# Half-precision products that nobody reads, placed on TensorE in the waits of a transformer tower's front

## The chip, the cores and the metric

The kernel runs on one core of a Trainium2 chip. Its time is device microseconds (us) of one launch over all 16 batches. TensorE (PE in the rows) multiplies, VectorE (DVE) and ScalarE (ACT) work element by element, GpSimd (POOL) issues indirect gathers, SyncE (SP) issues plain DMAs. The five run their own instruction streams and meet at semaphores.

## The reference, cut to what matters

A tower of four layers over x of 16 x 250 x 64; a window softmax makes 242 tokens of 64 channels of it. What matters here is the third feed-forward layer, which looks up rows of two tables by data-dependent indices.

```python
h = _L0_tok_ref(x, ...)                          # softmax over windows of 9
h = h + _L0_attn_ref(_layernorm(h), ...)         # attention
h = h + _L0_ffn_ref(_layernorm(h), ...)          # 64 experts, top 6, a 64x64 matrix each
h = h + _L1_attn_ref(_layernorm(h), ...)         # 16 heads of 4, linear attention
h = h + _L1_ffn_ref(_layernorm(h), ...)          # 8 experts, top 1, hidden 256
h = h + _L2_attn_ref(_layernorm(h), ...)         # causal attention with rotation
h = h + _L2_ffn_ref(_layernorm(h), ...)          # product keys, see below
h = h + _L3_attn_ref(_layernorm(h), ...)         # linear attention, 8 heads
h = h + _L3_ffn_ref(_layernorm(h), ...)          # the 120 highest tokens through an MLP

# in _L2_ffn_ref, per token and head (8 heads, 4096 rows each, 16 rows chosen):
kv_scores, indices = _pk(x, Wq_pk, pk_keys)
k = jnp.einsum('bnhk,bnhkd->bnhd', kv_scores, keys_table[ind])
v = jnp.einsum('bnhk,bnhkd->bnhd', kv_scores, values_table[ind])
# then causal attention of q over k, v within each head, and @ Wo
```

## The kernel before, in words

**Turns.** The kernel runs 19 turns, k = 0 to 18. In turn k, `front_tensor`, `front_vector` and `front_scalar` take batch k from the window softmax to the index search of the product keys (k < 16). In the same turn the table layer's attention runs for batch k-2 (`heads_tensor`), and the last two layers for batch k-3 (`back_tensor` and its like, cut into 18 slots that are put between the steps of the front, from turn 3 on). A turn is thus a front, about 130 us of short steps in which TensorE, VectorE and ScalarE hand one result around, and then a dense stretch of about 100 us in which VectorE searches the indices (`pick_vector`) while TensorE forms the last two heads of the table layer from the whole table (`dense_tensor`, lines 1464 to 1479).

**Gathers.** For the other six heads the rows come by indirect DMA: `gather_pool` issues 182 of them per batch (line 1147), 128 rows each, in 12 units of up to 16, into a buffer of 5 slots. It waits for the indices of the batch (the VectorE casts at lines 752 for batch 0 and 756 for the others), and for a unit's slot to be free, that is for the sum of the unit five before. `sum_rows` (lines 1168, 1174) multiplies a landed unit by its weights on TensorE and waits for its landing; `keep_sums` copies the sums out on ScalarE. `seen.due(n)` deals the units out over 21 places of a turn: in turn k the last units of batch k-2 are summed early in the front, then units 0 to 8 of batch k-1, five of them in the front and four in the dense stretch.

**Front steps that the prediction speaks of.** `ln_tensor` transposes a normalised y (line 422) and waits for ScalarE to copy it out. Then come: line 1047 and the attention (436, 461, 499); line 1056 and the first expert layer (1066, its products read by VectorE at 612 and 618); lines 1075 to 1090 of the linear attention; lines 1096, 1102, 1108 and 1110 of the second expert layer, read by VectorE at 716; lines 1117 and 1118, the second attention, and line 1131, the scores in which the index search begins. `placed_tensor` (line 1451) multiplies the one-hot matrices that VectorE makes at lines 1245 and 1248, at the head of a front. `turned_tensor` at the end of a turn transposes the indices (line 1567).

**Load of the half-precision constants.** `half_sb` holds 0/1 selection matrices in 16 bits; SP loads it at line 1674, and TensorE waits for it (`s_half`) only at the end of turn 0.

**Order.** Each engine's order is written out by hand in these functions; nothing reorders it. In turn 0 the front also folds weights (`fold_tensor`, chunks 0 to 7), the last of them just ahead of the first expert layer.

Of the kernel before, what the change touches and what calls it, by code (L numbers as in the profile page):

```python
# [84 lines left out]
class Count:  # L85


    def __init__(self):
        self.values, self.steps = {}, 0
        self.work, self.units, self.place = [], 0, 0  # L90
        self.heads, self.dense, self.back, self.of, self.items, self.points = False, False, False, 0, 0, 0

# [8 lines left out]
    def turn(self, k):  # L101
# [8 lines left out]
        self.back, self.of = k >= 3, k - 3  # L110
# [20 lines left out]
def tower(nc, x, xT, w64, w128, extra, lattice, pk_q, pk_k, rows, const, half, table, blocks, out):  # L131
# [12 lines left out]
    with ctx:  # L144
# [273 lines left out]
        def ln_tensor(pe, seen, src, units=0, parts=C):  # L418
            sum_rows(pe, seen, seen.due(units))
            pe.wait_ge(s_ln_y, seen(s_ln_y))  # L420
            for t in range(2):
                last = nc.tensor.transpose(ps[0][0:parts, tile(t)], src[:, t], K("ident")[:, 0:P])  # L422
            last.then_inc(s_ln_yT, 1)
            pe.wait_ge(s_yT_ready, seen(s_yT_ready))
# [63 lines left out]
        def att_tensor(pe, seen, q, k, val, causal, slots, fold=False):  # L488
            sims(pe, ps[1], q, k, causal).then_inc(s_att_sim, 1)
            back_tensor(pe, seen, slots[0])  # L490
            if fold:
                fold_tensor(pe, seen, range(1, 2))
            pe.wait_ge(s_att_exp, seen(s_att_exp))
            prs_T(pe, ps[2], 0, causal).then_inc(s_att_pT, 1)
            pe.wait_ge(s_att_pTc, seen(s_att_pTc))
# [13 lines left out]
        def fold_tensor(pe, seen, chunks):  # L509
# [11 lines left out]
            if 7 in chunks:  # L521
                pe.wait_ge(s_folded, seen(s_folded, 2))
                pe.wait_ge(s_others, 1)
# [481 lines left out]
        def front_tensor(pe, seen, b):  # L1005
            if b:
                pe.wait_ge(s_idx_ready, 2 * b)
                pe.wait_ge(s_wblk, b)
# [19 lines left out]
            for t in range(2):  # L1028
                for n in range(5):
# [3 lines left out]
                                            start=True, stop=True)  # L1033
            last.then_inc(s_tok_score, 1)
            if b == 0:
# [8 lines left out]
            ln_tensor(pe, seen, y, units=1)  # L1044
# [9 lines left out]
            ln_tensor(pe, seen, y2, units=1, parts=2 * C)  # L1054
# [6 lines left out]
            for n in range(16):  # L1061
                t, c = divmod(n, 8)
                if n >= 4:
                    pe.wait_ge(s_l0_prod, seen(s_l0_prod))
# [3 lines left out]
            seen(s_l0_prod, 4)  # L1068
            back_tensor(pe, seen, 5)
# [3 lines left out]
            ln_tensor(pe, seen, y, units=1)  # L1073
# [6 lines left out]
            back_tensor(pe, seen, 7)  # L1080
            pe.wait_ge(s_l1_kvn, seen(s_l1_kvn))
            for t in range(2):
                last = nc.tensor.matmul(ps[1][0:64, 0:64], kvn[:, t, 0:64], kvn[:, t, 64:128], start=t == 0, stop=t == 1)
            last.then_inc(s_l1_kv, 1)
            pe.wait_ge(s_l1_q, seen(s_l1_q, 2))
            pe.wait_ge(s_l1_m, seen(s_l1_m))
            nc.tensor.matmul(ps[1][0:64, 128:128 + T], m64[:, 0:64], qT[:, 0], start=True, stop=True).then_inc(s_l1_attT, 1)
            pe.wait_ge(s_l1_ret, seen(s_l1_ret))
            for t in range(2):
                last = nc.tensor.matmul(ps[3][0:P, C * t:C * t + C], qT[:, 1, tile(t)], W("l1_proj"), start=True, stop=True)  # L1090
            last.then_inc(s_l1_proj, 1)
            back_tensor(pe, seen, 9)
# [799 lines left out]
```

## Time and profile before

| | before |
|---|---|
| median of 3 runs | 3949.89 us (3946.77 to 3961.48) |
| time of the profiled execution | 3957.14 us |
| its span, first to last instruction | 3955.3 us |
| outside the span | 1.84 us |
| PE / DVE / POOL busy | 74% / 67% / 71% |
| ACT busy | 34% |
| mean granted TensorE clock | 0.73 of full speed |

The page's first part gives busy shares, its second the span in 40 slices with the clock that the throttle granted TensorE, its fourth the chain of work that ended last. The timeline rows read: start, length, engine, line, operation, result from operands, shape and count, and in brackets the idle time of the engine just before with what ended it.

### The profile page before, as it was taken

Reading aid. Unit: us, or ns where it says so; the run is one execution under the profiler, and the core shown is the slowest. Engines: PE = TensorE matmul, PEld = TensorE weight load, DVE = VectorE, ACT = ScalarE, POOL = GpSimd, SP = SyncE. Lnnn points to the kernel's source line nnn. Section 1 sums busy time; section 2 is a strip of 40 time slices with the busy share of each in tenths; the row PEclk is TensorE's granted clock in tenths of the full one; section 3 lists DMA queues with packets and bytes.
Section 4 is the critical chain, followed back from the end, with each engine's and each line's share of the span. In section 5 each row is a group of like instructions: output and inputs, shape, how many; then the busy total and the mean of one; then the engine's idle time right before and its main releaser. Section 6 shows DMA issues by size and latency. Waiting matters only on the chain.

```text
span 3955.3 us, 54188 instructions
## 1 busy us (share of the span) xinstructions
PE 2923.7 (74%) x16742; PEld 1735.7 (44%) x16742; DVE 2637.3 (67%) x12757; ACT 1362.6 (34%) x3554; POOL 2789.5 (71%) x2916
## 2 busy tenths in 40 slices
PE   5267678787778878787787878788777778777744
PEld 3133344453544435454453545445354444444533
DVE  4667657686776768677676867767686876767322
ACT  2122233333424333242433324243343424333422
POOL 0277677777777777777777777777777777777771
PEclk6568668696867869586786958668696877869855
DMA  3022223232322323232232323222232322223320
GB/s 83 14 60 84 63 69 86 55 95 60 86 69 70 86 53 94 60 86 69 70 85 54 95 60 86 68 70 85 53 95 60 86 70 74 75 58 90 86 54 10
DMA packets 123561, 279.33 MB, mean 71 GB/s; under 512 B 53676, under 2 KB 55724, under 8 KB 122886
## 3 DMA queue, kind: packets, MB, share of 16 engines
q0 software_dynamic: 93184, 191.03, 18.4%
q1 hardware_dynamic: 30086, 84.84, 6.7%
q8 instruction: 132, 2.16, 0.2%
q14 instruction: 159, 1.30, 0.1%
HBM read 274.68 MB, written 0.99 MB: 70 GB/s over the span
## 4 chain that ended last, share of the span: by engine, by line
PE 44%; DVE 40%; ACT 10%; issue 4%; POOL 2%; DMA 0%; SPq 0%; POOLq 0%; DVEq 0%; ACTq 0%
PE psum L1174 6%; PE psum L1479 4%; DVE lw L612 4%; DVE kvn L618 4%; DVE qT L1214 3%; PE psum L1108 2%; DVE cr L856 2%; DVE lw L808 2%; DVE kT L1214 2%; DVE i L804 2%; PE psum L461 2%; POOL rowbuf L1147 2%; DVE prT L1248 2%; DVE bv L851 2%; PE psum L1469 2%
## 5 line engine op out<-in xcount | busy, mean ns | idle before, releaser
L1147 POOL DMA_INDIRECT rowbuf<-table,idxT x2912 | 2789.3, 958 | 1081.5 <-issue 883.7
L1469 PE MATMUL psum<-ranks,half_sb 128*128 128x484 f16 x512 | 202.7, 396 | 259.7 <-DVE kT L1214 127.1
L1214 DVE SCALAR_TENSOR_TENSOR qT<-psum,actT 128x484 f32<-128x484 f32 x256 | 167.3, 653 | 212.3 <-ACT actT L1003 212.2
L1479 PE MATMUL psum<-qT,ring 128*128 128x242 f32 x1024 | 280.6, 400 | 0.0
L1479 PE MATMUL psum<-kT,ring 128*128 128x242 f32 x1024 | 264.9, 382 | 0.0
L1066 PE MATMUL psum<-latt,yT 64*121 64x512 f32 x512 | 220.3, 877 | 48.7 <-DVE lw L612 47.6
L1469 PEld LDWEIGHTS psum<-ranks,half_sb 128*128 128x128 f16 x512 | 50.6, 99 | 445.0 <-DVE qT L1214 253.6
L1003 ACT ACTIVATE sm<-psum 128x484 f32<-128x484 f32 x256 | 147.7, 577 | 249.9 <-PE psum L1465 249.9
L1174 PE MATMUL psum<-rowbuf,wmain 128*32 128x128 f32 x4608 | 212.7, 343 | 24.8 <-DMA rowbuf<-table,idxT 24.8
L1479 PEld LDWEIGHTS psum<-qT,ring 128*128 128x128 f32 x1024 | 219.9, 215 | 19.7 <-issue 2.2
L1464 PE MATMUL psum<-score_hi,half_sb 128*128 128x484 f16 x512 | 202.1, 395 | 31.2 <-ACT actT L1003 28.8
L1479 PEld LDWEIGHTS psum<-kT,ring 128*128 128x128 f32 x1024 | 200.1, 197 | 30.8 <-issue 4.6
L1003 ACT ACTIVATE actT<-psum 128x484 f32<-128x484 f32 x256 | 146.9, 574 | 184.1 <-PE psum L1465 183.9
L1465 PE MATMUL psum<-score_lo,half_sb 128*128 128x484 f16 x512 | 200.8, 392 | 0.0
L409 ACT ACTIVATE std<-mv,eps 121x2 f32<-121x2 f32 x112 | 33.0, 294 | 465.3 <-DVE mv L393 464.6
L1174 PEld LDWEIGHTS psum<-rowbuf,wmain 128*32 128x32 f32 x4608 | 154.9, 136 | 57.9 <-DMA rowbuf<-table,idxT 25.4
L1214 DVE SCALAR_TENSOR_TENSOR kT<-psum,sm 128x484 f32<-128x484 f32 x256 | 166.3, 649 | 14.6 <-ACT sm L1003 13.9
L612 DVE TENSOR_TENSOR lw<-psum,sc 121x512 f32<-121x512 f32 x256 | 159.6, 682 | 8.0 <-PE psum L1066 5.4
L422 PE MATMUL psum<-const_sb,y 121*64 121x121 f32 x192 | 59.5, 412 | 142.7 <-DVE y L403 142.5
L1066 PEld LDWEIGHTS psum<-latt,yT 64*121 64x121 f32 x512 | 90.8, 247 | 160.5 <-DVE lw L612 131.4
L618 DVE TENSOR_REDUCE kvn<-lw 121x32 f32<-121x2048 f32 x64 | 146.3, 2286 | 2.2
L1187 ACT ACTIVATE kvT<-psum 128x32 f32<-128x32 f32 (+2 forms) x224 | 43.4, 211 | 263.0 <-PE psum L1174 257.8
(365 smaller groups left out, 6374.7 us busy)
## 6 DMA issues: line engine op xcount, KB each, us to landing
ring<-blocks SPq DMA_DIRECT2D x128, 512.0 KB
rowbuf<-table,idxT POOLq DMA_INDIRECT x2912
xwin<-x SPq DMA_DIRECT2D x32, 272.2 KB
xT_sb<-xT SPq DMA_DIRECT2D x32, 62.5 KB
const_sb<-const SPq DMA_DIRECT2D x1, 1227.0 KB
half_sb<-half SPq DMA_DIRECT2D x1, 1182.0 KB, 21.4
rowbuf<-lattice SPq DMA_DIRECT2D x1, 1024.0 KB, 14.0
out<-h SPq DMA_DIRECT2D x16, 60.5 KB
```

Source lines behind the costliest of these rows:

```text
L461: last = nc.tensor.transpose(bank[0:P, slot(j, t):slot(j, t) + P], pr[:, i, t * T + j * P:t * T + (j + 1) * P], K("ident")[:, 0:P])
L612: nc.vector.tensor_tensor(lw[:, n % 4].rearrange("p (d e) -> p d e", d=8), ps[(0, 1, 2, 4)[n % 4]][0:P, :].rearrange("p (d e) -> p d e", d=8),
L618: nc.vector.tensor_reduce(kvn[:, t, 32 * (c // 4):32 * (c // 4) + 32], lw[:].rearrange("p b (d e) -> p (b d) e", d=8), AX.X, ALU.add).then ...
L1003: nc.scalar.activation(expd[j % 2], ps[4][:, 0:DENSE * T], ACT.Exp, scale=1.0 / SCALE).then_inc(s_d_exp, 1)
L1066: nc.tensor.matmul(ps[(0, 1, 2, 4)[n % 4]][0:P, :], yT2[own, tile(t)], latt[own, 512 * (c // 2):512 * (c // 2) + 512], start=True, stop=Tr ...
L1147: pool.indirect_dma_start(rowbuf[:, n % SLOTS, i], None, table, bass.IndirectOffsetOnAxis(ap=idxT[b % 2][:, at:at + 1], axis=0))\
L1174: last = nc.tensor.matmul(ps[7][32 * g:32 * g + 32, 0:128], weights_of(b, u * GROUP + i), rowbuf[:, (b * UNITS + u) % SLOTS, i], start=a == 0,
L1214: nc.vector.scalar_tensor_tensor(masked[j % 2], ps[5][:, 0:DENSE * T], 64.0, expd[j % 2], ALU.is_gt, ALU.mult)\
L1464: nc.tensor.matmul(ps[4][:, 0:DENSE * T], half_of("sel", 128 * j), score_hi[:], start=True, stop=False)
L1465: nc.tensor.matmul(ps[4][:, 0:DENSE * T], half_of("sel", 128 * j), score_lo[:], start=False, stop=True)\
L1469: nc.tensor.matmul(ps[5][:, 0:DENSE * T], half_of("sel", 128 * j), ranks[:], start=True, stop=True)\
L1479: last = nc.tensor.matmul(ps[6][:, h * T:h * T + T], ring[:, load % RING, n % LOAD, h], masked[j % 2][:, h * T:h * T + T], start=j == 0 an ...
```

## The change

TensorE gets a helper, `warm_tensor`, that issues n products of a 128 x 128 half-precision constant with 484 columns of another constant into a PSUM bank that is free at that place; nothing reads the result. It does so in turns 1 to 15, and in turn 0 from the end of the weight folding on, for which TensorE now waits there for the load of `half_sb`. The products stand ahead of waits in the front: 4 at its head, one after each of the 16 placed one-hot products, 2 and 3 at the window softmax, some ahead of each wait for a normalised y and 2 behind each transpose, 3 at each of two points inside the first expert layer (n of 8 and 12) and 22 behind it, and so on; 6 in `turned_tensor`. No step is moved or taken away.

```diff
+        self.warm = False
...
-        self.back, self.of = k >= 3, k - 3
+        self.back, self.of, self.warm = k >= 3, k - 3, 1 <= k < B
...
+        def warm_tensor(pe, seen, n, bank=4):
+
+            for _ in range(n if seen.warm else 0):
+                nc.tensor.matmul(ps[bank][:, 0:DENSE * T], half_of("sel"), half_of("sel", 0, DENSE * T), start=True, stop=True)
+
+        def ln_tensor(pe, seen, src, units=0, parts=C, warm=0, bank=4):
             sum_rows(pe, seen, seen.due(units))
+            warm_tensor(pe, seen, warm, bank)
             pe.wait_ge(s_ln_y, seen(s_ln_y))
...
             last.then_inc(s_ln_yT, 1)
+            warm_tensor(pe, seen, 2, bank)
             pe.wait_ge(s_yT_ready, seen(s_yT_ready))
...
             sims(pe, ps[1], q, k, causal).then_inc(s_att_sim, 1)
             back_tensor(pe, seen, slots[0])
+            warm_tensor(pe, seen, 3)
...
             prs_T(pe, ps[2], 0, causal).then_inc(s_att_pT, 1)
+            warm_tensor(pe, seen, 2)
...
             if 7 in chunks:
                 pe.wait_ge(s_folded, seen(s_folded, 2))
+                pe.wait_ge(s_half, 16)
+                seen.warm = True
                 pe.wait_ge(s_others, 1)
...
                 pe.wait_ge(s_idx_ready, 2 * b)
+                warm_tensor(pe, seen, 4, bank=2)
                 pe.wait_ge(s_wblk, b)
...
+                if t == 0 and seen.dense:
+                    warm_tensor(pe, seen, 2, bank=5)
             last.then_inc(s_tok_score, 1)
+            if seen.dense:
+                warm_tensor(pe, seen, 3, bank=5)
...
-            ln_tensor(pe, seen, y, units=1)
+            ln_tensor(pe, seen, y, units=1, warm=8)
...
-            ln_tensor(pe, seen, y2, units=1, parts=2 * C)
+            ln_tensor(pe, seen, y2, units=1, parts=2 * C, warm=8)
...
                 if n >= 4:
+                    if n in (8, 12):
+                        warm_tensor(pe, seen, 3, bank=3)
                     pe.wait_ge(s_l0_prod, seen(s_l0_prod))
...
             seen(s_l0_prod, 4)
+            warm_tensor(pe, seen, 22, bank=3)
             back_tensor(pe, seen, 5)
...
-            ln_tensor(pe, seen, y, units=1)
+            ln_tensor(pe, seen, y, units=1, warm=8, bank=3)
...
             back_tensor(pe, seen, 7)
+            warm_tensor(pe, seen, 9)
             pe.wait_ge(s_l1_kvn, seen(s_l1_kvn))
...
             last.then_inc(s_l1_kv, 1)
+            warm_tensor(pe, seen, 2)
...
+            warm_tensor(pe, seen, 2)
             pe.wait_ge(s_l1_ret, seen(s_l1_ret))
...
             last.then_inc(s_l1_proj, 1)
+            warm_tensor(pe, seen, 8)
             back_tensor(pe, seen, 9)
 
-            ln_tensor(pe, seen, y, units=1)
+            ln_tensor(pe, seen, y, units=1, warm=6)
...
-            ln_tensor(pe, seen, y, units=1)
+            ln_tensor(pe, seen, y, units=1, warm=14)
...
+            warm_tensor(pe, seen, 5)
             pe.wait_ge(s_l2_rope, seen(s_l2_rope))
...
-            ln_tensor(pe, seen, y2, units=1, parts=2 * C)
+            ln_tensor(pe, seen, y2, units=1, parts=2 * C, warm=4)
...
+            warm_tensor(pe, seen, 4)
             pe.wait_ge(s_pk_copied, seen(s_pk_copied, 2))
...
                                  start=n == 0, stop=n == 15).then_inc(s_placed, 1)
+                warm_tensor(pe, seen, 1, bank=5)
...
             last.then_inc(s_ranks_T, 1)
+            warm_tensor(pe, seen, 6, bank=3)
             pe.wait_ge(s_pk_wgt, seen(s_pk_wgt))
```

## Rows read from the trace of the kernel before

**Rows 1.** The page: busy time of the engines; the last chain's shares by engine.
```profile
PE 2923.7 (74%) x16742; PEld 1735.7 (44%) x16742; DVE 2637.3 (67%) x12757; ACT 1362.6 (34%) x3554; POOL 2789.5 (71%) x2916
...
PE 44%; DVE 40%; ACT 10%; issue 4%; POOL 2%; DMA 0%; SPq 0%; POOLq 0%; DVEq 0%; ACTq 0%
```

**Rows 2.** Waits of POOL: what for, us in total, times, the longest.
```profile
POOL rowbuf L1147 <- issue: 883.7, 2900, 0.3
...
POOL rowbuf L1147 <- DVE idxT L756: 25.3, 6, 13.6
```

**Rows 3.** Lines 1147 and 756: durations min/median/max in ns, first and last start.
```profile
L1147 POOL DMA_INDIRECT rowbuf<-table,idxT x2912: 940/945/1724, 171.3 to 3870.2; - x195
```
```profile
L756 DVE CAST idxT<-psum x15: 334/348/349, 413.0 to 3635.2; 128x182 uint32<-128x182 f32 x15
```

**Rows 4.** Timeline of POOL: a long gather, and the first of batch 6.
```profile
1552.75 1.72 POOL L1147 DMA_INDIRECT rowbuf<-table,idxT  x1 [0.30 <-issue]
...
1564.46 0.96 POOL L1147 DMA_INDIRECT rowbuf<-table,idxT  x1 [2.35 <-DVE idxT L756]
```

**Rows 5.** Timeline of PE, turn 0 and the last unit's sum; PE's wait for units.
```profile
62.40 2.91 PE L1066 MATMUL psum<-latt,yT 64*121 64x512 f32 x8 [1.93 <-DVE lw L612]
...
3872.72 1.70 PE L1174 MATMUL psum<-rowbuf,wtail 128*32 128x128 f32 x11 [4.38 <-DMA rowbuf<-table,idxT]
```
```profile
PE psum L1174 <- DMA rowbuf<-table,idxT: 46.4, 5, 12.7
```

**Rows 6.** Windows: length, then busy PE PEld DVE ACT POOL, PEclk, DMA share, GB/s.
```profile
82.00:97.00 15.00, 5.92 (x20) 3.31 (x20) 7.13 (x23) 4.93 (x9) 0.00 (x0) 0.50 0.00 0
97.00:113.00 16.00, 14.78 (x24) 5.73 (x24) 2.85 (x17) 4.57 (x6) 0.00 (x0) 0.50 0.00 0
113.00:140.00 27.00, 14.78 (x39) 6.60 (x39) 9.83 (x37) 7.52 (x16) 0.00 (x0) 0.50 0.00 1
```
```profile
1568.00:1698.00 130.00, 100.86 (x501) 54.60 (x501) 78.33 (x239) 39.71 (x92) 98.70 (x103) 0.60 0.22 58
1698.00:1799.60 101.60, 80.58 (x537) 52.70 (x537) 86.11 (x559) 43.83 (x125) 75.39 (x80) 0.93 0.32 93
```

**Rows 7.** Timeline of turn 0: second expert layer on PE, its last reader on DVE.
```profile
101.26 3.75 PE L1108 MATMUL psum<-w_sb,actT 128*121 128x512 f32 x4
```
```profile
112.79 0.69 DVE L716 TENSOR_TENSOR lw<-psum,sc 121x512 f32<-121x512 f32 x1 [5.00 <-PE psum L1110]
```

**Rows 8.** Lines 1110 and 1022: ns min/median/max over the whole span.
```profile
L1110 PE MATMUL psum<-w_sb x64: 587/800/1205, 104.9 to 3506.8; 1*121 1x512 f32 x64
```
```profile
L1022 PE MATMUL psum<-xT_sb,w_sb x288: 364/606/663, 10.9 to 3414.6; 64*64 64x242 f32 x144
```

**Rows 9.** Timeline of PE: half-precision products of 484 columns at either clock.
```profile
1573.75 4.06 PE L1451 MATMUL psum<-prT,half_sb 128*128 128x484 f16 x10
```
```profile
1699.09 0.37 PE L1465 MATMUL psum<-score_lo,half_sb 128*128 128x484 f16 x1
1699.29 0.37 PE L1469 MATMUL psum<-ranks,half_sb 128*128 128x484 f16 x1
```

**Rows 10.** Timeline of PE in turn 6: steps of the front with and without a gap.
```profile
1590.28 0.61 PE L422 MATMUL psum<-const_sb,y 121*64 121x121 f32 x2
1591.35 1.06 PE L1047 MATMUL psum<-yT,l_a 64*64 64x242 f32 x2 [0.46 <-ACT yT L416]
...
1629.99 1.09 PE L1622 MATMUL psum<-i,cs 64*121 64x72 f32 x4 [7.47 <-DVE i L1300]
...
1672.55 0.40 PE L422 MATMUL psum<-const_sb,y 121*64 121x121 f32 x2 [3.55 <-DVE y L403]
1673.40 1.06 PE L1117 MATMUL psum<-yT,l_qw 64*64 64x242 f32 x2 [0.46 <-ACT yT L416]
```

**Rows 11.** Timeline of SP at the start, and landing of half_sb in the DMA view.
```profile
6.94 0.35 SPq L1674 DMA_DIRECT2D half_sb<-half  x1
```
```profile
half_sb<-half SPq DMA_DIRECT2D x1, 1182.0 KB, 21.4
```

More of the change, by code:

```diff
@@ L416, in ln_scalar @@
                 nc.scalar.activation(dst, ps[0][0:parts, 0:T], ACT.Copy).then_inc(s_yT_ready, 1)
-        def ln_tensor(pe, seen, src, units=0, parts=C):
+        def warm_tensor(pe, seen, n, bank=4):
+            for _ in range(n if seen.warm else 0):
+                nc.tensor.matmul(ps[bank][:, 0:DENSE * T], half_of("sel"), half_of("sel", 0, DENSE * T), start=True, stop=True)
+        def ln_tensor(pe, seen, src, units=0, parts=C, warm=0, bank=4):
             sum_rows(pe, seen, seen.due(units))
+            warm_tensor(pe, seen, warm, bank)
             pe.wait_ge(s_ln_y, seen(s_ln_y))
```

## The prediction

> **What bounds the kernel now.** The page misleads at first sight. It shows PE 74% busy at a mean clock of 0.73, and a last chain of 44% PE and 40% DVE with 2% POOL [rows 1]. Whoever reads only that expects a faster TensorE to come straight off the end. So I read the waits of the engine that is busy in every slice, POOL. Before its first gather it waits for the first batch's indices; later it waits for a cast six times, 25.3 us in all; before all but a dozen of its 2912 gathers stands nothing but 0.3 us of issue [rows 2]. Its first gather starts at 171.3 us and its last at 3870.2 [rows 3], and what follows needs the last one: the last sum starts at 3872.72, right behind a wait for the landing, and PE had waited up to 12.7 us for units before it [rows 5]: it was there first.
>
> So the span is a sum along POOL: 171.3 before the first gather; 2789.3 busy (the page's 2789.5 less its four memsets) and 883.7 of issue, 3673.0 us for 2912 gathers or 1.2613 us each; 25.3 us of waits for casts [rows 1, 2]; then 3955.3 - 3871.2 = 84.1 us from the last gather's end to the end. 171.3 + 3673.0 + 25.3 + 84.1 = 3953.7, against a span of 3955.3: all but 1.6 us.
>
> A batch takes POOL 182 x 1.2613 = 229.6 us. The compute side takes as long: the 15 casts lie from 413.0 to 3635.2, 14 intervals of 230.2 us [rows 3]. The two are within 0.3% of each other. That is why the page's chain runs through PE and DVE while POOL hardly waits. A shorter turn can only take away POOL's waits; a longer one costs nearly its whole length 14 times.
>
> **What the fillers change in a turn.** TensorE's granted clock is 0.60 in turn 6's front and 0.93 in its dense stretch [rows 6]. Half-precision products of 484 columns start 0.41 us apart in a front (ten in 4.06) and 0.20 us apart at the full clock (1699.09, 1699.29) [rows 9]; that is the price of a filler at either level. A turn holds about 159 of them, counted in the diff: 65 us if the clock stays at 1.2 GHz, 32 us at 2.4. That this kernel's own products of the same shape keep a 0.93 clock is why I expect the fillers to raise it.
>
> What a front gains is the time in which DVE or ACT waits for PE. I add it up in turn 0, where no older batch lies between. Behind the first expert layer, from 82 to 140 us, PE is busy 5.92 + 14.78 + 14.78 = 35.5 us, all at clock 0.50 [rows 6], in steps that the next engine waits for. The second expert layer is 112.79 - 101.26 = 11.5 us of it [rows 7], nothing but PE's long products, which go from 1205 to 587 ns at the full clock [rows 8]: 5.7 us less. The other 24 us are short steps with a fixed part. Products of 242 columns go from 606 to 364 ns, by 40% [rows 8]; a transpose with its copy from 1591.35 - 1590.28 = 1.07 to 1673.40 - 1672.55 = 0.85 us, by 21% [rows 10]. At 31%, between the two, they give 7.5. Together 13.2 us. The first expert layer gives nothing: PE waits there for VectorE's products at line 612, as at 62.40 [rows 5], not the other way round.
>
> **Turn 0** counts one to one, as POOL starts when its cast is done. PE idles for microseconds behind each fill here, so I take the clock as granted for five sixths: **-11 us**. Bounds: 6 (half the gain) and 14. The added wait for the constants costs nothing: the load is issued at 6.94 and lands 21.4 us later [rows 11], before 29 us. PE comes to it ahead of the first expert layer, of whose 16 products the ninth starts at 62.40 [rows 5]; eight of at most 1.2 us [rows 8] stand before it, so not before 50. If it landed late, the whole first front would stand behind it.
>
> **Turn 1.** The longest wait for a cast, 13.6 us [rows 2], is that of batch 1, whose cast starts at 413.0 [rows 3]; it exceeds the 0.3 of issue by 13.3. Turn 0's shift moves POOL and turn 1 alike, so only turn 1's own front pays this off. It has the steps above plus the first attention (about 3 us more), less fillers ahead of work that is ready (below, about 2 us) and with a cold start: 12 us of 13.3, **-12**, bounds 7 and 13.3.
>
> **Turns 2 to 15.** Five more waits of 2.35, each 2.05 above issue [rows 2, 4]: **-10.3** if turns get shorter than 229.6 at all. They should: in turn 6 the same additions over the front, with the older batch's PE work now halved too, give about 16 us. Most of this goes nowhere. What is late next is the landing: POOL's rows come every 16 x 1.2613 = 20.2 us, and PE, 16 us early, will stand at line 1174 for the fourth and fifth unit. A turn settles at 229.6 us.
>
> **What the fillers cost.** Where PE has a gap they are covered: 22 at the full clock are 4.4 us in a gap of 7.47 [rows 10]. Where a row has no gap in brackets (1590.28 [rows 10]; four more such steps in this front) and at the head of the front they stand ahead of ready work: some 8 + 3 + 6 + 4 + 6 products, 5 us at 0.20 less what the halved work before them freed, net about 2 us a turn, already taken off. The 16 among the placed products run at 0.20 + 0.20 instead of 0.41: no change. PE's instructions grow by about 5000 of 33,000 [rows 1]; no row prices their fetching. I take nothing; 1 us a turn would still be inside the slack. After turn 15 nothing is filled, and the 84.1 us tail stays.
>
> **The rate of the gathers** is the term that nothing here should move. But it has a soft part: the median gather is 945 ns and some take up to 1724 [rows 3, 4]; 3673.0 - 2912 x 1.245 = 48 us in all lie above 0.945 + 0.30 each. The Trainium skill ("SBUF — State Buffer", "SBUF: two separate sides") says that VectorE and GpSimd share a port pair by an exclusive lock, so that a VectorE operation in a two-port mode keeps descriptors from being written. By that rule the loss depends on how VectorE's operations fall against the gathers, which a moved front changes; the trace agrees so far as a few gathers are longer, like that at 1552.75, while most keep to the median.
>
> **Sum.** 3957.14 - 11 - 12 - 10.3 = 3923.8; I say **3924 us**. This is against the profiled execution. The median of the runs is 7 us lower; as the later waits are what can differ between runs (25.3 us here, and 3946.77 would be about 15), and they vanish, the sum holds for the median too, as 0.66% below 3949.89.
>
> **Rivals.**
> *The clock is the bound (chance 2%).* If the chain of the page were right and nothing else came due, 14 more turns would give 16 us each: 3924 - 224 = 3700. Against it: POOL's 3673.0 us of gathers alone leave no room. The Trainium skill ("TensorE: Matmul & The Clock Gate", "Terms") prices a throttled stretch at its time x (1 - K/N). By that rule half of all time at the lower level would come back, over 1000 us; the rows of POOL speak against it.
> *Half a gain (16%).* The clock falls back in the idle holes between fills, since DVE-bound stretches remain: turn 0 gives 6, turn 1 gives 7 and the rest as before: 3957.1 - 6 - 7 - 10.3 = 3934, within 0.5%.
> *The gathers slow down (5%).* If the soft 48 us grow by half, 24 us come back: 3948. As likely (5%) they shrink by a third: 3908.
> *The fillers stand in the way (8%), slower.* The place is the front's steps without a gap. If the clock is not granted, about 45 fillers at 0.41 us stand ahead of ready work: 18 us a turn with nothing gained, 3957 + 14 x 18 = 4209; with half of it, 4083; at +5 us a turn, 4027. It decides as soon as a turn's net change is above zero, since the turn has no slack against 229.6.
> *The forecast: 64%.*
>
> **How the numbers follow.** Inside the forecast the bounds are 3957.1 - 14 - 13.3 - 10.3 = 3919.5 and 3957.1 - 8 - 9 - 10.3 = 3930, with some 5 us of rate either way. A range from 3908 to 3942 takes in the forecast, the half gain and the better rate; it leaves out the slower case, most of the slower gathers and the full clock gain, under 2 in 10. About 0.5% (20 us, so 3930.1) is what a measurement of this kernel can tell from no change. Faster by more: 60% of the forecast's 64%, with 2% and 5%, and a part of the half gain: 0.73. Within: 0.19. Slower: 0.08.
>
> **What would show it.** Right: POOL's first gather near 160; the wait at batch 1 under 5 us and no later wait for line 756 above a few tenths; casts still about 229.6 us apart; waits of PE at line 1174 for DMA up from 46.4 us to above 150; a front clock near 1; line 1110 at a median near 600 ns; the tail still 84 us. Wrong: casts more than 230 us apart (fillers in the way), a first gather still near 170 (no clock in turn 0), or a mean gather away from 1.261 us.

## The result and the profile after

| | before | changed |
|---|---|---|
| median of the runs side by side, us | 3961.61 (3945.88 to 3970.80, 22 runs) | 3945.59 (3941.90 to 3949.35, 22 runs) |
| ratio | | 0.9964, 95% interval 0.9955 to 0.9973 |
| profiled execution, us (span) | 3957.14 (3955.3) | 3943.18 (3941.4) |
| mean granted clock of TensorE | 0.73 | 0.878 |

The change makes the kernel faster, by 0.36%, where the forecast was 0.66%. The direction and the bounding engine were as forecast; the size was not, and 3945.6 lies 3.6 us above the range's upper end; the profiled 3943.2 lies 1.2 us above it. The kernel before varies more from run to run than its first three times showed (median 3949.89 there, 3961.61 here). The steps below are those of one execution of each kernel, whose spans differ by 13.9 us; the medians differ by 16.0.

The page of the changed kernel answers to [rows 1]; the line PEclk is the granted clock in 40 slices.
```profile
PE 3040.5 (77%) x19236; PEld 1737.3 (44%) x19236; DVE 2633.8 (67%) x12757; ACT 1361.0 (35%) x3554; POOL 2796.9 (71%) x2916
...
PEclk7689889898999989898998989899898989988855
...
POOL 62%; issue 20%; DVE 8%; PE 7%; ACT 2%; DMA 0%; SPq 0%; POOLq 0%; DVEq 0%; ACTq 0%
```
The chain of the page now says what the sum along POOL said before: POOL and its issue are 82% of it, where PE and DVE were 84% [rows 1]. POOL's work stayed nearly what it was; the compute side stopped being level with it. The waits of POOL and the rows of lines 1173 and 768 (1147 and 756 before) answer to [rows 2, 3], and PE's wait for units to [rows 5]:
```profile
POOL rowbuf L1173 <- issue: 885.5, 2906, 0.3
POOL rowbuf L1173 <- DVE idxT L764: 166.5, 1, 166.5
POOL rowbuf L1173 <- DVE idxT L768: 6.8, 1, 6.8
```
```profile
L1173 POOL DMA_INDIRECT rowbuf<-table,idxT x2912: 940/944/1814, 166.9 to 3856.2; - x195
```
```profile
L768 DVE CAST idxT<-psum x15: 336/348/349, 402.9 to 3604.6; 128x182 uint32<-128x182 f32 x15
```
```profile
PE psum L1200 <- DMA rowbuf<-table,idxT: 209.1, 55, 13.8
```
All five later waits are gone, one wait for a cast is left of six, and PE stands 209 us for rows where it stood 46. The costliest groups of the page give the gathers' busy time and the fillers themselves:
```profile
L1173 POOL DMA_INDIRECT rowbuf<-table,idxT x2912 | 2796.7, 960 | 1060.0 <-issue 885.5
L422 PE MATMUL psum<-half_sb 128*128 128x484 f16 x2494 | 719.1, 413 | 32.4 <-ACT pr L1003 23.9
```
The same sum along POOL, term by term (a wait of 2.35 us stands in place of 0.30 of issue, so five of them gone are 10.3, not 11.8):

| term | before | after | change | forecast |
|---|---|---|---|---|
| first gather starts | 171.3 | 166.9 | -4.4 | -11 |
| wait for batch 1 | 13.6 | 6.8 | -6.7 | -12 |
| five later waits above issue | 10.3 | 0 | -10.3 | -10.3 |
| gathers and their issue | 3673.0 | 3682.2, with 1.5 for five issues that were waits | +7.7 | 0 |
| behind the last gather | 84.1 | 84.3 | +0.2 | 0 |
| sum | | | -13.5 | -33.3 |

The span moved by 13.9. Three terms missed: turn 0, turn 1 and the rate of the gathers.

**Turn 0.** The windows answer to [rows 6], at their places in the changed kernel:
```profile
80.00:95.00 15.00, 12.32 (x45) 5.12 (x44) 7.40 (x26) 4.25 (x7) 0.00 (x0) 0.73 0.00 1
95.00:109.00 14.00, 12.91 (x49) 5.69 (x48) 5.30 (x21) 5.54 (x8) 0.00 (x0) 0.98 0.00 0
109.00:136.00 27.00, 22.31 (x66) 8.97 (x63) 8.47 (x38) 8.48 (x17) 0.00 (x0) 0.62 0.00 0
```
and the timeline of PE shows three groups of fillers in it:
```profile
78.72 3.40 PE L422 MATMUL psum<-half_sb 128*128 128x484 f16 x8 [3.86 <-DVE u L404]
81.92 0.41 PE L429 MATMUL psum<-const_sb,y 121*64 121x121 f32 x2
...
92.92 4.36 PE L422 MATMUL psum<-half_sb 128*128 128x484 f16 x14
97.11 0.37 PE L429 MATMUL psum<-const_sb,y 121*64 121x121 f32 x2
...
117.86 2.20 PE L422 MATMUL psum<-half_sb 128*128 128x484 f16 x5 [0.37 <-ACT v_sb L982]
```
The clock is at its upper level for the expert layer, and at the lower one for most of what follows it. And the fillers themselves stand in the way when it is low: eight took 3.40 us after a gap of 3.86, and the transposes of line 429 (422 before) follow them without a gap; fourteen took 4.36, and the transposes behind them start at 97.11, 1.45 us later than in the kernel before, where PE had stood waiting for them:
```profile
95.66 0.61 PE L422 MATMUL psum<-const_sb,y 121*64 121x121 f32 x2 [3.15 <-DVE y L403]
```
Five took 2.20, which take 1.19 in the kernel with the denser start, below, at the upper level.

How much of this is this one execution? Four more of the kernels below have the same turn 0, instruction for instruction. Their first gathers start at 165.6, 168.0, 168.5 and 170.3, against 166.9 here and 171.3 before. So turn 0's fillers bring between 1.0 and 5.7 us in these five, and never the 6 of the prediction's lower bound.

### The profile page after: what moved, and what is told of

It reads as the page before. It is cut to its first block, busy times and chain, and to the rows that moved or that the text cites. A ratio compares the mean times of both kernels' runs of the same rounds, so it can differ in the third digit from the quotient of the medians.

```text
span 3941.4 us, 59144 instructions
## 1 busy us (share of the span) xinstructions
PE 3040.5 (77%) x19236; PEld 1737.3 (44%) x19236; DVE 2633.8 (67%) x12757; ACT 1361.0 (35%) x3554; POOL 2796.9 (71%) x2916
## 4 chain that ended last, share of the span: by engine, by line
POOL 62%; issue 20%; DVE 8%; PE 7%; ACT 2%; DMA 0%; SPq 0%; POOLq 0%; DVEq 0%; ACTq 0%
POOL rowbuf L1173 62%; PE psum L422 1%; DVE lw L624 1%; DVE kvn L630 1%; DVE lw L820 1%; PE psum L1200 1%; PE psum L1506 1%; DVE qT L1240 1%; DVE i L816 1%; DVE i L830 0%; DVE cr L868 0%; DVE kT L1240 0%; PE psum L469 0%; DVE v L825 0%; DVE bv L863 0%
## 5 line engine op out<-in xcount | busy, mean ns | idle before, releaser
L1173 POOL DMA_INDIRECT rowbuf<-table,idxT x2912 | 2796.7, 960 | 1060.0 <-issue 885.5
L422 PE MATMUL psum<-half_sb 128*128 128x484 f16 x2494 | 719.1, 413 | 32.4 <-ACT pr L1003 23.9
L422 PEld LDWEIGHTS psum<-half_sb 128*128 128x128 f16 x2494 | 240.2, 107 | 352.3 <-issue 177.1
L1200 PE MATMUL psum<-rowbuf,wmain 128*32 128x128 f32 x4608 | 194.0, 321 | 145.1 <-DMA rowbuf<-table,idxT 145.1
L1240 DVE SCALAR_TENSOR_TENSOR qT<-psum,actT 128x484 f32<-128x484 f32 x256 | 166.9, 652 | 189.3 <-ACT actT L1015 189.1
L1085 PE MATMUL psum<-latt,yT 64*121 64x512 f32 x512 | 186.1, 701 | 47.6 <-DVE lw L624 46.4
L1200 PEld LDWEIGHTS psum<-rowbuf,wmain 128*32 128x32 f32 x4608 | 142.6, 127 | 172.7 <-DMA rowbuf<-table,idxT 153.7
```

Of the source, the lines that this page charges most:

```text
L422: nc.tensor.matmul(ps[bank][:, 0:DENSE * T], half_of("sel"), half_of("sel", 0, DENSE * T), start=True, stop=True)
L1085: nc.tensor.matmul(ps[(0, 1, 2, 4)[n % 4]][0:P, :], yT2[own, tile(t)], latt[own, 512 * (c // 2):512 * (c // 2) + 512], start=True, stop=Tr ...
L1173: pool.indirect_dma_start(rowbuf[:, n % SLOTS, i], None, table, bass.IndirectOffsetOnAxis(ap=idxT[b % 2][:, at:at + 1], axis=0))\
L1200: last = nc.tensor.matmul(ps[7][32 * g:32 * g + 32, 0:128], weights_of(b, u * GROUP + i), rowbuf[:, (b * UNITS + u) % SLOTS, i], start=a == 0,
L1240: nc.vector.scalar_tensor_tensor(masked[j % 2], ps[5][:, 0:DENSE * T], 64.0, expd[j % 2], ALU.is_gt, ALU.mult)\
```

## The experiments

Each table entry is from the profile of that kernel, except the times. A slow gather is one over 1.0 us; its excess is what it took above the median of 0.945 (the expectations call the same sum "above 1.0"). Times in the table are in us, and the ratio is to the kernel before in runs side by side. The kernels were run in three groups, in which the kernel before had medians of 3959.8, 3964.4 and 3957.5; so a few us between two rows of the last column but one show nothing by themselves.

| kernel | first gather | wait batch 1 | all waits for casts | gathers busy | tail | median, us | ratio (95%) |
|---|---|---|---|---|---|---|---|
| before | 171.3 | 13.6 | 25.3 | 2789.3 | 84.1 | 3961.6 | |
| changed | 166.9 | 6.8 | 6.8 | 2796.7 | 84.3 | 3945.6 | 0.9964 (0.9955 to 0.9973) |
| from turn 1 | 171.1 | 3.1 | 3.1 | 2798.7 | 84.1 | 3949.4 | 0.9971 (0.9958 to 0.9984) |
| two columns | 172.6 | 12.8 | 30.3 | 2793.6 | 84.1 | 3956.5 | 0.9992 (0.9978 to 1.0005) |
| turns 0 and 1 | 168.5 | 4.3 | 21.8 | 2792.5 | 84.1 | 3951.8 | 0.9982 (0.9964 to 1.0001) |
| no placed fillers | 165.6 | 3.1 | 3.1 | 2796.5 | 84.2 | 3942.4 | 0.9952 (0.9936 to 0.9968) |
| one-hot form | 170.3 | 14.8 | 14.8 | 2787.6 | 84.3 | 3941.9 | 0.9947 (0.9928 to 0.9965) |
| one-hot form, on before | 170.7 | 18.8 | 73.3 | 2782.9 | 84.2 | 3996.1 | 1.0098 (1.0079 to 1.0117) |
| denser start | 158.1 | 6.8 | 6.8 | 2798.5 | 84.3 | 3938.1 | 0.9938 (0.9918 to 0.9959) |
| tail filled | 168.0 | 3.1 | 3.1 | 2799.7 | 70.8 | 3931.2 | 0.9923 (0.9906 to 0.9941) |
| last three together | 165.7 | 0 | 0 | 2785.6 | 70.9 | 3916.9 | 0.9899 (0.9880 to 0.9918) |

**Fillers from turn 1 on.** Turn 0 is that of before, without the added wait:
```diff
-                pe.wait_ge(s_half, 16)
-                seen.warm = True
```


> The changed kernel with no fillers and no added wait in turn 0, the rest kept. Theory (turn 0 counts one to one, and the clock is what shortens it): the first gather starts at 171 us again, 4.4 later than in the changed kernel, the wait before batch 1 stays at about 7 us since turn 1's own front is unchanged, and the time is 4.4 us above the changed kernel's, about 3950. Rival (turn 0's gain is only moved into the wait of batch 1): the wait at batch 1 shrinks by 4 us and the time stays at 3946.


Turn 0's fillers are worth 3.8 us of the median, near the edge of what two rows can tell. The wait at batch 1 is 3.1 us here and 6.8 in the changed kernel, but that isn't turn 0's doing: the kernel with a filled tail has the changed kernel's turns 0 and 1, and its wait is 3.1 too. What counts is when batch 1's indices are cast: at 404.0 here, at 402.9 and 400.3 in those two, and at 413.0 before [rows 3].

**Fillers of two columns.** The same instructions, at the same places, without the work:
```diff
-                nc.tensor.matmul(ps[bank][:, 0:DENSE * T], half_of("sel"), half_of("sel", 0, DENSE * T), start=True, stop=True)
+                nc.tensor.matmul(ps[bank][:, 0:2], half_of("sel"), half_of("sel", 0, 2), start=True, stop=True)
```


> Every filler is issued, but over 2 columns and not 484. Theory (the clock that the fillers win shortens the turns, and the shifted work lengthens the gathers): the front's clock falls back to about 0.6, casts lie 230 to 232 us apart, several waits of some 2 us for line 768 return, the first gather starts near 171, and the time is that of the kernel before within 8 us. Rival (the gathers run slower because 2494 more products have to be issued and fetched): the mean gather stays at 1.2645 us against 1.2613 and the time is 9 us above the kernel before. Rival (the order of the fillers alone does it, not the clock): the time is that of the changed kernel.


The granted clock is 0.725, and the time that of before within the interval. So it is the fillers' work, through the clock, that brings the gain; and five thousand more instructions cost at most some 2 us, by the upper end of the interval.

**How much shorter a turn gets.** To see the front alone, the gathers were halved in both kernels (every second gather of batches 1 to 15 is left out, so that rows are missing in the sums):
```diff
+                    if b and i % 2:
+                        continue
...
-            return sum(16 * size(m % UNITS) for m in range(n % SLOTS, n + 1, SLOTS))
+            return sum(16 * (size(m % UNITS) if m < UNITS else (size(m % UNITS) + 1) // 2) for m in range(n % SLOTS, n + 1, SLOTS))
```


> The kernel before, with every second gather of batches 1 to 15 left out; the sums read old rows there, so the output differs. This measures what a turn takes when POOL does not set it. Theory: casts of the kernel before lie 229 to 232 us apart in the middle, about what POOL needed. Rival (compute had much slack already and POOL alone set the pace): 220 us or less.

> The changed kernel, with every second gather of batches 1 to 15 left out; the sums read old rows there, so the output differs. Theory: with no wait for landings a turn takes 16 us less than in the kernel before under the same cut, 214 to 218 us, and the time falls by over 150 us against that kernel. Rival (the fillers cost as much as the clock gives once the older batch's work stands between): under 5 us a turn less.


The casts, without fillers and then with them:
```profile
L756 DVE CAST idxT<-psum x15: 347/348/349, 410.4 to 3617.1; 128x182 uint32<-128x182 f32 x15
```
```profile
L768 DVE CAST idxT<-psum x15: 337/349/349, 401.1 to 3413.3; 128x182 uint32<-128x182 f32 x15
```
(3617.1 - 410.4) / 14 = 229.05 us a turn, and (3413.3 - 401.1) / 14 = 215.16. The fillers shorten a turn by 13.9 us, near the 16 that the prediction had. With all gathers it shows nowhere, as a batch of gathers takes 229.6 us. Before, the two were level: 229.05 against 229.6.

**Fillers in turns 0 and 1 alone.**
```diff
-        self.back, self.of, self.warm = k >= 3, k - 3, 1 <= k < B
+        self.back, self.of, self.warm = k >= 3, k - 3, k == 1
```


> The change with its fillers in turns 0 and 1 alone; turns 2 to 15 are those of the kernel before. Theory A: the fillers of the later turns keep the front ahead of the gathers, so without them GpSimd waits for some five later batches again, 2 to 3 us each, and the time is 8 to 12 us above the changed kernel's, 3953 to 3958; the slow gathers at the one-hot operations fall back to some 36 if those fillers were what brought them. Theory B: all that the change gives comes from turns 0 and 1, and the later turns have their slack from them: no waits beyond batch 1, and the time stays within 3 us of 3945.


```profile
POOL rowbuf L1173 <- DVE idxT L768: 21.8, 10, 4.3
```
The later waits are back, nine behind the one for batch 1. The median is 6 us above the changed kernel's, which its runs, between 3935.4 and 3964.8, don't set clear of it; the waits do. So the fillers of turns 2 to 15 give the steady part of the gain: they shorten each turn by 14 us, and what comes of it is that 17.5 us of waits (21.8 - 4.3), 14.8 above issue, stay away. The slow gathers at the one-hot operations are 44 here with 14.1 us of excess, between the 36 before and the 51 of the changed kernel.

**Why the gathers got slower: not the placed fillers.**
```diff
-                warm_tensor(pe, seen, 1, bank=5)
```


> The change, without the one half-precision product behind each placed product of the one-hot stage (16 a turn, some 256 in all); every other filler stays. In the changed kernel 51 gathers that overlap the one-hot operations of VectorE took over 1.0 us, with 18.4 us above 1.0 together, against 36 and 13.2 us before, and GpSimd's gathers with their issue took 9.2 us longer in all. Theory A: fillers beside the one-hot stage slow these gathers: here about 36 of them are slow again, busy and issue of GpSimd fall by some 5 us, and the time is near 3940.5. Theory B: fillers don't reach the gathers, and which of them are slow goes by how the front lies against the one-hot operations: about 51 slow ones stay, and the time stays at 3945 or rises by up to 2 us, as the placed products find a lower clock in turns 0 and 1.


The slow gathers at the one-hot operations stay 51, with 18.1 us of excess, and the busy time 2796.5. The median is 3.2 us lower, which isn't clear of the spread: these 16 fillers a turn do nothing for or against anything that shows. The kernel with fillers of two columns has 52 slow gathers too, at the clock of before and with its casts 231.2 us apart, so neither the clock nor an earlier front is needed for it.

**The form of the one-hot operation.** The timelines of POOL and VectorE in the changed kernel show what holds a gather:
```profile
1546.30 1.28 POOL L1173 DMA_INDIRECT rowbuf<-table,idxT  x1 [0.30 <-issue]
1547.89 0.96 POOL L1173 DMA_INDIRECT rowbuf<-table,idxT  x1 [0.30 <-issue]
```
```profile
1546.06 0.71 DVE L1274 SCALAR_TENSOR_TENSOR prT<-pr,const_sb 128x484 f16<-128x484 f16 x1
1546.69 0.39 DVE L1271 TENSOR_SCALAR prT<-pr,const_sb 128x484 f16<-128x484 f16 x1
1547.01 0.71 DVE L1274 SCALAR_TENSOR_TENSOR prT<-pr,const_sb 128x484 f16<-128x484 f16 x1
1547.64 0.39 DVE L1271 TENSOR_SCALAR prT<-pr,const_sb 128x484 f16<-128x484 f16 x1
```
The first gather starts while an operation of line 1274 runs, and ends 0.81 us after that operation's end at 1546.77. The second starts beside one of line 1271, whose end comes 0.14 us into it, and ends 0.82 us after that. All 51 slow gathers at the one-hot operations end 0.81 to 0.82 us after the end of one, and in 50 of them it is line 1274's. In the whole kernel 163 of 168 slow gathers end 0.80 to 0.83 us after the end of some VectorE operation. It goes by what that operation reads. Take the gathers that started at least 0.15 us after an operation had begun, and 0.23 or more before its end. Line 1274 held all 42 of them, line 889 all 16 and line 578 all 15, and each reads two tensors of SBUF, the memory beside the engines. Line 1240 has the same form as line 1274 but reads one of its tensors from PSUM, where TensorE writes; it held none of 82:
```profile
1742.68 0.94 POOL L1173 DMA_INDIRECT rowbuf<-table,idxT  x1 [0.31 <-issue]
```
```profile
1742.35 0.66 DVE L1240 SCALAR_TENSOR_TENSOR kT<-psum,sm 128x484 f32<-128x484 f32 x1
```
The Trainium skill ("SBUF — State Buffer", "SBUF: two separate sides") says that GpSimd and a VectorE operation that is in a two-port mode, or has two inputs in SBUF while GpSimd's reads SBUF, exclude each other, and that whichever starts first has the ports for its whole instruction. The trace agrees, by 42 of 42 against none of 82.

The experiment gives line 1271's operation the form of line 1274's:
```diff
-                    nc.vector.tensor_scalar(hot[:, n % 4], picked[:, 1], code, K("rank", 128), ALU.is_equal, ALU.mult)\
+                    nc.vector.scalar_tensor_tensor(hot[:, n % 4], picked[:, 1], code,
+                                                   K("rank", 128).broadcast_to([128, DENSE * T]), ALU.is_equal, ALU.mult)\
```


> The change, with the 8 one-hot operations of a turn written as one operation over three inputs (the rank row as a broadcast tensor in place of a scalar operand), which computes the same values. Theory A: a gather is held while VectorE runs the present form of the one-hot operation; in the other form the slow gathers there vanish, GpSimd's busy time and issue fall by up to the 18.4 us that these gathers have above 1.0 us each, and the time is near 3928 to 3932. Theory B: the slow gathers come from something else, such as traffic or the rows asked for: some 50 of them stay in the stretch of the one-hot operations and the time is 3945, or more if the other form takes VectorE longer than the 14 us that a turn has to spare.


```profile
L1271 DVE SCALAR_TENSOR_TENSOR prT<-pr,const_sb 128x484 f16<-128x484 f16 x128 | 91.7, 716 | 0.0
```
The operation goes from 401 to 716 ns, 2.5 us more of VectorE in a turn, and yet the slow gathers beside the one-hot operations go from 51 to 22, their excess from 18.4 to 7.0, and the gathers' busy time by 9.1 us. So Theory A has the direction, but not the size of the time nor the reason: a gather that is held is held as long as before, 0.81 to 0.82 us past an operation's end, and 7 of the 22 by line 1271 in its new form. The first pair here is a held one, the second is not:
```profile
1546.19 1.32 POOL L1173 DMA_INDIRECT rowbuf<-table,idxT  x1 [0.31 <-issue]
1555.63 0.96 POOL L1173 DMA_INDIRECT rowbuf<-table,idxT  x1 [0.30 <-issue]
```
```profile
1545.97 0.72 DVE L1275 SCALAR_TENSOR_TENSOR prT<-pr,const_sb 128x484 f16<-128x484 f16 x1 [0.20 <-DVE h L1281]
1555.06 0.72 DVE L1271 SCALAR_TENSOR_TENSOR prT<-pr,const_sb 128x484 f16<-128x484 f16 x1
```
Two operations now take 1.27 us, as long as a gather with its issue. So gathers in a row meet the operations at the same place, and at 1554.37, 1555.63 and 1556.90 that is 0.15 us ahead of an operation's end, where it costs 0.02. With the form of before two operations take 0.95, and the place moves from gather to gather. That this is why fewer are held fits the rows; no run tests it.

The median is 3.7 us below the changed kernel's, which isn't clear of the spread. The profiled execution, the slowest of its six at 3945.6, had a low clock in turn 0, its first gather at 170.3, and waited 14.8 us for batch 1, which together take back the 9.1.

The same edit on the kernel before:


> The kernel before with only the 8 one-hot operations of a turn in the form over three inputs, no fillers. Theory A: the present form holds gathers up without any filler too (36 slow ones there, 13.2 us above 1.0 each): 20 or fewer stay slow, and GpSimd's busy time and issue fall by 6 to 9 us; but the front, which has no slack here, is 2.5 us of VectorE longer in each turn, so waits for batches grow by 10 to 25 us and the time is level or slower, 3955 to 3975. Theory B: VectorE's extra time is hidden even here, and the time falls by the 6 to 9 us of the gathers, 3952 to 3956.


```profile
POOL rowbuf L1147 <- DVE idxT L756: 73.3, 13, 18.8
```
The gathers gain 6.4 us there too (2789.3 to 2782.9, with 29 slow gathers at the one-hot operations for 36), but the waits grow from 25.3 to 73.3, and the time by 38.6 us. The casts lie 233.1 us apart (417.2 to 3680.7 in 14 turns), against 230.2 before: the 2.5 us that VectorE takes longer in a turn come back in full, with 0.4 more, and batch 1 adds 5. The expectation had the mechanism, and about half of the size. In the changed kernel the same 2.5 us bring no wait behind batch 1. That is what the fillers gave and the time alone doesn't tell: 14 us of slack a turn.

**A denser start.** More fillers in the waits of turns 0 and 1, and none at two places where they stood cold ahead of ready work. The core of it:
```diff
-            warm_tensor(pe, seen, 22, bank=3)
+            warm_tensor(pe, seen, 22 + (16 if b == 0 else 10 if b == 1 else 0), bank=3)
...
-            warm_tensor(pe, seen, 9)
+            warm_tensor(pe, seen, 9 + (11 if b < 2 else 0))
...
-            warm_tensor(pe, seen, 6, bank=3)
+            warm_tensor(pe, seen, 6 if b else 0, bank=3)
```


> The change, with more fillers in turns 0 and 1 alone (after the expert products 38 and 32 for 22, ahead of the state's products 20 for 9, ahead of the experts' transposes 23 and 17 for 14, in the attention 7 for 3), and without the first 4 of turn 1 and the 6 of turn 0 that ran at the low clock ahead of work that was ready. Theory A: turn 0 gave 4.4 us and not 11, and turn 1 6.7 and not 12, because the clock still fell in their waits and cold fillers stood ahead of ready work; so the first gather comes near 160 to 162 us (166.9 in the changed kernel), GpSimd's wait for batch 1 falls from 6.8 us to under 3, and the time is near 3935 to 3938. Theory B: what is left of turns 0 and 1 isn't TensorE's at all (VectorE, ScalarE and transfers set it): the first gather stays at 165 to 168 and the time at 3943 to 3947.


```profile
80.00:95.00 15.00, 13.45 (x67) 6.10 (x66) 8.90 (x32) 4.55 (x8) 0.00 (x0) 1.00 0.00 1
95.00:109.00 14.00, 12.91 (x50) 5.67 (x49) 6.40 (x25) 5.54 (x8) 0.00 (x0) 1.00 0.00 0
109.00:136.00 27.00, 15.19 (x71) 6.42 (x69) 15.46 (x113) 8.60 (x16) 0.00 (x0) 0.91 0.00 1
```
With the clock at 1.00, 1.00 and 0.91 the first gather is at 158.1: 13.2 us before that of the kernel before, as much as the prediction's steps give at the full clock. The second expert layer has 5.5 of them, where it was given 5.7: PE's products there take 98.64 to 104.59, and took 101.26 to 112.68 before. That the sum fits to the tenth is luck, with the clock not full in the last window and the transposes at 82.34 still 0.9 us later than before. The wait for batch 1 stayed at 6.8, for POOL came 8.8 us earlier and turn 1 didn't get shorter. So the estimate of what the clock is worth was right, and the share of time for which it is granted was wrong.

**The tail.** Fillers in turns 17 and 18 too, ahead of waits: 27 at each of four pairs of heads in turn 17 and 72 in turn 18, 180 in all by the counts of the two profiles (the expectation says 27 and 76). Of these 153 stand behind the last gather. The core of it:
```diff
+            if seen.last:
+                warm_tensor(pe, seen, {1: 9, 2: 2, 4: 9, 5: 1, 6: 5, 7: 2, 9: 12, 11: 2, 14: 24, 15: 2, 16: 4}.get(slot, 0))
```


> The change, with fillers also in the last two turns: 27 among the heads of turn 17 and 76 among the back work of turn 18, in its waits. In the changed kernel TensorE ran the tail at a granted clock of 0.50 and the tail behind GpSimd's last gather took 84.3 us. Theory A: TensorE's products in the chain of the tail are paid at half clock, and with the clock held the tail takes 70 to 76 us, the time near 3932 to 3937. Theory B: the chain there is VectorE's, ScalarE's and the writes', or the fillers stand ahead of ready work as they did in turn 0: the tail stays within 3 us of 84 and the time within 3 us of 3945.


The tail in windows, of the changed kernel and of this one:
```profile
3857.00:3941.00 84.00, 41.94 (x177) 28.41 (x177) 20.33 (x76) 25.58 (x76) 0.14 (x1) 0.50 0.01 2
```
```profile
3857.00:3870.00 13.00, 9.77 (x45) 5.22 (x46) 0.98 (x2) 2.98 (x15) 0.61 (x1) 0.57 0.04 11
3870.00:3928.00 58.00, 49.80 (x286) 26.17 (x284) 19.37 (x74) 22.58 (x62) 0.00 (x0) 0.99 0.01 2
```
The clock goes from 0.50 to 0.99 and the tail from 84.3 to 70.8 us. Here TensorE's steps alternate with ScalarE's and VectorE's on the path that sets the end, and no gather hides the gain. The median is 14.4 us below the changed kernel's: 180 fillers here give nearly as much as the whole change.

**The three together.**


> The change with the three edits that were measured singly: denser fillers in turns 0 and 1 (first gather 158.1 us against 166.9), the one-hot operations in the form over three inputs (one-hot slow gathers 22 against 51, 7.0 us against 18.1 above 1.0 us each), and fillers in the last two turns (tail 70.8 against 84.3 us). Theory A: each sits at a place of its own on GpSimd's path (ahead of its first gather, in its rate, behind its last gather), so they add: 8.8 + 9 + 13.5 = some 31 us, the time 3912 to 3918. Theory B: what comes early at the start is waited for at batch 1, and part of what the gathers gain is waited for at later batches, as the front becomes the bound again: only the tail's 13.5 us and half of the rest stay, the time 3920 to 3927, with waits for batches of over 10 us together in the profile.


```profile
POOL rowbuf L1174 <- issue: 885.4, 2906, 0.3
POOL rowbuf L1174 <- DVE idxT L765: 165.3, 1, 165.3
POOL rowbuf L1174 <- PE psum L1201: 1.5, 5, 0.3
```
No wait for a cast is left, the gathers take 2785.6 us, 11.1 less, and the median is 3916.9, 28.7 us below the changed kernel and 1.0% below before. The three medians alone are 7.5, 3.7 and 14.4 below it, 25.6 together: they add within the spread. In the profiled execution, the fastest of its five, the terms are 1.2 at the first gather, 6.5 at batch 1, 11.1 of gathers and 13.4 of tail, 32.2 of the 32.3 us of span. The first gather came at only 165.7, though turn 0 has the very fillers of the denser start. PE's timelines of the two, denser start first:
```profile
91.58 3.03 PE L422 MATMUL psum<-half_sb 128*128 128x484 f16 x14
...
97.77 1.01 PE L1126 MATMUL psum<-w_sb,actT 128*121 128x8 f32 x8 [1.05 <-ACT actT L972]
98.64 1.96 PE L1132 MATMUL psum<-w_sb,actT 128*121 128x512 f32 x4
```
```profile
91.53 3.03 PE L423 MATMUL psum<-half_sb 128*128 128x484 f16 x14
...
97.73 1.73 PE L1127 MATMUL psum<-w_sb,actT 128*121 128x8 f32 x8 [1.05 <-ACT actT L973]
99.31 3.75 PE L1133 MATMUL psum<-w_sb,actT 128*121 128x512 f32 x4
```
Both came alike and at the same times as far as the idle time of 1.05 us; then the clock held in one and fell in the other, and the four products took 3.75 instead of 1.96. The window of the latter kernel answers to the second one of the denser start, as busy and at another clock:
```profile
95.00:109.00 14.00, 12.91 (x28) 5.32 (x25) 2.64 (x16) 5.25 (x7) 0.00 (x0) 0.63 0.00 0
```

## Why the prediction was wrong, step by step

**The sum along POOL** held: bounding engine, later waits (-10.3), tail, PE's wait for rows above 150 us and casts about 229 us apart. The turn's 16 us were 13.9, and went nowhere, as said. The rival by which the clock is the bound fell: the mean clock rose from 0.73 to 0.88, and 14 us of 3955 came of it. By the rule of the Trainium skill ("TensorE: Matmul & The Clock Gate", "Terms") on throttled time it would be hundreds, an estimate from the two mean clocks; the measurement decides, for most of that time isn't on the path that sets the end. The front's clock in turn 6 went from 0.60 to 0.86, not near 1.

**Turn 0, "the clock as granted for five sixths: -11 us"**, failed. Measured: -4.4, below even the bound of 6. The 13.2 us at the full clock were right, as the denser start shows. What failed is five sixths: from 80 to 136 us the windows had 0.73, 0.98 and 0.62, 0.74 in the mean, so that the upper level was granted for under half of the time. And fillers at the lower clock delayed the work behind them, by 1.45 us at one place. That cost was priced for turn 1 only, and at 0.20 us a filler. The sign "line 1110 at a median near 600 ns" was badly chosen:
```profile
L1134 PE MATMUL psum<-w_sb x64: 587/686/1205, 102.8 to 3474.6; 1*121 1x512 f32 x64
```
These products come in pairs, of 686 and 587 ns at the upper level and 1205 and 1056 at the lower. Of the 64, 31 were at the upper level before and 58 are now, so 686 is a full-clock value too.

**Turn 1, "-12"**, failed by the same step: -6.7, below its bound of 7. Here too one execution says little. Two more kernels have the same turns 0 and 1, and in them the wait is 3.1 and 4.3, so that the term is -10.5 and -9.3: short of 12 as well, but inside its bounds. First gather and wait are best read as one number, the time of batch 1's cast: 390 by the two terms, measured 402.9, 400.3 and 401.1 in these three (413.0 before [rows 3]), and 392.9 in the last kernel, where POOL doesn't wait for it.

**The rate of the gathers, "unchanged"**, failed by +7.7 us, a term that the prediction had named as soft (48 us) and given 5%. Slow gathers went from 148 with 34.8 us of excess to 168 with 43.9; those beside the one-hot operations from 36 with 13.2 to 51 with 18.4. What makes a gather slow is shown by the rows: a VectorE operation with two inputs in SBUF that runs as the gather starts. The prediction names the two-port modes for it; in 50 of the 51 it is line 1274's, the form with two inputs. Why more gathers meet it in the changed kernel stays open. The six kernels with all gathers that keep the one-hot operations' form and have fillers in turns 2 to 15, at full length or of two columns, have 50 to 52 slow gathers there, the two without have 36 and 44; neither the placed fillers nor the clock is the cause, and how the front falls against the gathers was argued and not measured.

**The rival "half a gain"** came nearest: -6, -7 and -10.3 were its terms, at 3934; add the gathers' 7.7 and it is 3941.5, within 2 us of the profiled 3943.2. The two misses were treated as cases apart, each with its own chance, and both happened.

**The chances** don't follow from their own terms. 60% of 64%, with 2% and 5%, is 0.45, and the half gain's 3934 is short of the 3930.1 that counted as faster by more; 0.73 was written. The measured 0.36% lies under the 0.5%, for which 0.19 was left. And the median, taken to be 7 us below the profiled time, was 4.5 above it in 22 runs.

## What to carry to other kernels

Filling an engine's waits keeps its clock up, but the gain is only that of the stretches where this engine is on the path that sets the end: here the start, the tail, and the slack of the turns between. Look for such stretches first: 180 fillers in the last two turns gave nearly as much as 2500 elsewhere. Where two sides of a pipeline are level, price slack as well as time: the same 2.5 us a turn cost 38.6 us in one kernel and nothing in the other. And give a filler its price at the lower clock (0.41 us) wherever the wait it stands in may be shorter than the fill.

## What was not expected of the hardware

TensorE's clock fell from 2.4 to 1.2 GHz in one execution and held in the other, behind the same work at the same times. The Trainium skill ("TensorE: Matmul & The Clock Gate", "What's actually happening") says that the point of change differs from run to run; the two traces agree, and here it goes with 7.6 us at the first gather (158.1 and 165.7).

A gather waits for the VectorE operation that runs as it starts, if that operation reads two tensors of SBUF: it then ends 0.81 to 0.82 us after the operation's end, and takes its 0.94 undisturbed if one of the two is in PSUM (none of 82 held). So the length of such an operation isn't the loss; where its end falls in a gather sets it. A longer form of line 1271 left 22 held gathers of 51 and gave back 9.1 us, for 2.5 us a turn of VectorE, as long as VectorE has room for it.
